# Graph network kernel: second layer gets its bias through turned features, its gathers are shared four to four in every third step, and the last layer likewise with one sum

**Trace summary.** The page is one execution under the profiler, slowest core; times in us unless marked ns, Lnnn a source line. Parts: engine busy times, 40 slices in busy tenths (PEclk is TensorE's granted clock), DMA queues, the critical chain, the costliest instruction groups (busy, mean ns, idle before and its releaser), DMA issues. The chain is left out here.

```text
span 6669.6 us, 149783 instructions
## 1 busy us (share of the span) xinstructions
PE 5497.2 (82%) x42095; PEld 4016.5 (60%) x42095; DVE 5941.2 (89%) x6933; ACT 3096.4 (46%) x5301; POOL 4881.3 (73%) x4609
## 2 busy tenths in 40 slices
PE   6676767677765799996999799979996987968885
PEld 3343433343433577775888588858885987945553
DVE  8999999999999777776999699969997987959996
ACT  5666666666665433333444344434442000025553
POOL 7888777777776677776777677767776776757775
PEclk8989898988897899998999899989998998979998
DMA  5444444444444333333444344434443332322221
GB/s 168 162 161 160 159 158 162 158 162 158 158 158 146 102 105 105 104 105 78 118 116 117 82 117 117 118 82 117 117 118 72 79 71 61 78 39 54 53 53 34
DMA packets 821080, 747.22 MB, mean 112 GB/s; under 512 B 307526, under 2 KB 568513, under 8 KB 820732
## 3 DMA queue, kind: packets, MB, share of 16 engines
q1 hardware_dynamic: 447868, 346.14, 19.6%
q10 hardware_dynamic: 237552, 311.17, 13.2%
q0 software_dynamic: 135568, 88.78, 8.4%
HBM read 427.70 MB, written 317.85 MB: 112 GB/s over the span
## 5 line engine op out<-in xcount | busy, mean ns | idle before, releaser
L617 POOL DMA_INDIRECT xg<-node_table,idx x3166 | 2994.8, 946 | 1154.3 <-issue 881.9
L955 PE MATMUL psum<-kw_sb,arena 128*128 128x256 f32 x6464 | 1734.5, 381 | 0.3 <-DVE arena L1310 0.3
L890 PE MATMUL psum<-arena 128*128 128x144 bf16 x22410 | 1529.3, 227 | 191.4 <-ACT arena L748 124.9
L890 PEld LDWEIGHTS psum<-arena 128*128 128x128 bf16 x22410 | 1447.0, 98 | 299.8 <-issue 242.4
L1319 DVE TENSOR_REDUCE arena<-arena 128x64 f32<-128x1024 f32 x1010 | 1221.6, 1210 | 167.0 <-PE psum L911 166.7
L552 POOL DMA_INDIRECT xg<-in_x_rep,idx x808 | 1142.7, 1414 | 249.9 <-issue 223.1
L1310 DVE TENSOR_TENSOR arena<-psum,xg 128x1024 f32<-128x1024 f32 x1010 | 1222.0, 1210 | 96.3 <-PE psum L957 77.7
L955 PEld LDWEIGHTS psum<-kw_sb,arena 128*128 128x128 f32 x6464 | 1041.8, 191 | 344.2 <-issue 97.8
L826 PE MATMUL psum<-arena,wa_sb 128*128 128x512 f32 x808 | 572.1, 847 | 490.4 <-DVE arena L1097 485.4
L757 ACT COPY arena<-psum 128x128 f32<-128x128 f32 x707 | 185.9, 263 | 1597.1 <-PE psum L932 1577.5
L1121 DVE TENSOR_TENSOR_SCAN arena<-arena 128x1026 f32<-128x1026 f32 x404 | 905.5, 2283 | 0.3 <-issue 0.3
(11 more groups left out here) (216 smaller groups left out, 6105.9 us busy)
## 6 DMA issues: line engine op xcount, KB each, us to landing
softmax_sums<-arena ACTq DMA_DIRECT2D x202, 1024.0 KB, 5.9
arena<-edge_hidden SPq DMA_DIRECT2D x606, 256.0 KB
arena<-start_mask SPq DMA_DIRECT2D x202, 256.0 KB, 3.7
edge_hidden<-arena ACTq DMA_DIRECT2D x202, 256.0 KB
xg<-node_table,idx POOLq DMA_INDIRECT x3166
running_sums<-arena ACTq DMA_DIRECT2D x707, 64.0 KB
arena<-src_key SPq DMA_DIRECT2D x404, 96.0 KB
arena<-ef_parts SPq DMA_DIRECT2D x1212, 21.0 KB
```

The source lines that it names most:

```text
L617: pool.indirect_dma_start(xg3[:, b, k * F:(k + 1) * F], None, tables[p], bass.IndirectOffsetOnAxis(ap=idx3[:, b, k:k + 1], axis=0)).then_i ...
L890: last = te.matmul(ps_g(p, b, k), hot[b][:, (j * m + k) * P:(j * m + k + 1) * P], xs[part][:, j * GF:(j + 1) * GF], start=(j == 0 and part ...
L955: last = te.matmul(o, hb[q][:, k * P:(k + 1) * P], kw3_sb[:, :], start=True, stop=p == 1)
```

**Timings so far.**

- median of 3 runs: 6675.14 us (6670.99 to 6676.27)
- profiled execution: 6671.39 us, span 6669.6 us
- busy, share of the span: PE 82%, PE weight load 60%, DVE 89%, ACT 46%, POOL 73%

**Computes.**

```python
def second(nodes, edge_attr, kW1, kb1, kW2, kb2, kW3, kb3, root_W, root_b, edge_index):
    w = _kernel_net(edge_attr, kW1, kb1, kW2, kb2, kW3, kb3).reshape(-1, 16, 16)   # h @ kW3 + kb3, h has 128 columns
    for i in range(4):
        msg = jnp.einsum('ei,eio->eo', nodes[src], w)
        agg = jax.ops.segment_sum(msg, dst, num_segments=n) * inv_deg
        nodes = jax.nn.gelu(agg + nodes @ root_W[i] + root_b[i])
    return nodes

def last(h, efeat, src, dst, W1, b1, W2, b2, bias, gamma, beta):
    w = (jax.nn.relu(efeat @ W1 + b1) @ W2 + b2).reshape(E, 16, 16)                # 64 hidden columns
    msg = jnp.einsum('ei,eio->eo', h[src], w)
    out = jax.ops.segment_sum(msg, dst, num_segments=N) / jnp.maximum(deg, 1.0)[:, None] + bias
    r = jax.nn.relu(out)
    return batchnorm(r, gamma, beta)
x = _layernorm(x + first(x, ...)); x = _layernorm(x + second(x, ...)); x = _layernorm(x + third(x, ...)); x = _layernorm(x + last(x, ...))
```

**Patch.**

- Phases 2 to 4: the bias matmul of each tile goes; `turn_x`, `copy_xt` and the second matmul of `turn_in` come in as in phase 1, and the turned running sum goes to bank 7. GpSimd's gather and VectorE's pick wait for `xt_ready` as well.
- Phases 2 to 4 and 7: where a step uses buffer 2 (every third), four tiles come by TensorE and four by GpSimd, in place of three and five.
- SyncE: keys are asked for ahead of the indices of the step before, and ahead of the hidden rows (or of ef_parts) of two steps before.
- Phase 7: one `message` for each step over both halves (128x2048 elements) in place of two; ScalarE's copy of the turned sum stands one half step earlier.

```diff
--- before.py
+++ after.py
@@ -62,7 +62,9 @@
 def tiles_by_pe(p, b=0):
     if plain(p):
         return 6 if b == 2 else 5
-    return 2 if p == 1 else 3
+    if p == 1:
+        return 2
+    return 4 if b == 2 else 3
 
 
 def tiles_by_pool(p, b=0):
@@ -289,13 +291,13 @@
         at[0] = 0
 
         hb = [take(CH) for _ in range(3)]
-        prod = [take(2 * CH) for _ in range(2)]
+        prod = take(4 * CH)
         m6 = [take(CH // 2, R6).bitcast(bf16) for _ in range(2)]
         h1 = [take(CH) for _ in range(2)]
         h3 = h1
         keys = [take((6 if b == 2 else 5) * P // 2).bitcast(f16) for b in range(3)]
         hot = [take(NG * (6 if b == 2 else 5) * P // 2).bitcast(bf16) for b in range(3)]
-        apart = take(NG * 3 * P // 2).bitcast(bf16)
+        apart = take(NG * 4 * P // 2).bitcast(bf16)
         picked = take(6 * GF)
         msg = [take(RW) for _ in range(3)]
         run = [take(P) for _ in range(3)]
@@ -325,15 +327,15 @@
         ps_xt = bank(7, RW + P)[:, RW:RW + P]
 
         def ps_out(p):
-            return bank(7, CH)[:, 2 * RW:3 * RW] if p == 1 else bank(5, RW)
+            return bank(5, RW) if plain(p) else bank(7, CH)[:, 2 * RW:3 * RW]
 
         def ps_g(p, b, k):
 
-            first = (((0, 1), (2, 3), (4, 6))[b] if plain(p) else (6,))[k // 3]
+            first = (((0, 1), (2, 3), (4, 6))[b] if plain(p) else (6, 5 if p == L3 else 4))[k // 3]
             return psum[:, first * CH + (k % 3) * GF:first * CH + (k % 3 + 1) * GF]
 
         def ps_picks(p, b, k, n):
-            first = (((0, 1), (2, 3), (4, 6))[b] if plain(p) else (6,))[k // 3]
+            first = (((0, 1), (2, 3), (4, 6))[b] if plain(p) else (6, 5 if p == L3 else 4))[k // 3]
             return psum[:, first * CH:first * CH + n * GF].rearrange("p (k f g) -> p k f g", f=F, g=GROUP)
 
         ps_t, ps_o = bank(4), bank(5)
@@ -519,13 +521,13 @@
                     sp.dma_start(keys[b][:, 0:m * P], key_d[bass.ds(s_ * (R * P) + (R - m) * P, m * P)].partition_broadcast(P))\
                       .then_inc(key_loaded[b], 16)
 
-                stages = [(load_keys, 0, 0), (load_idx, 2 if plain(p) else 0, 0)]
+                stages = [(load_keys, 0, 0), (load_idx, 0 if p == 1 else 2, 0)]
                 if p == 1:
                     stages += [(load_m6, 1, None)]
                 elif p == L3:
-                    stages += [(load_m6, 2, None)]
+                    stages += [(load_m6, 4, None)]
                 elif p < L2:
-                    stages += [(load_hidden, 2, None)]
+                    stages += [(load_hidden, 4, None)]
                 half_steps(sp, stages)
                 if p == 1:
                     for q in range(3):
@@ -610,8 +612,8 @@
                             pool.wait_ge(in_ready, s_ + (steps_before(p) - 2))
                         else:
                             pool.wait_ge(w_free, s_ * 2 + (halves_before(p) - 2))
-                            if p == 1:
-                                pool.wait_ge(xt_ready, s_ - 2)
+                            if p < L2:
+                                pool.wait_ge(xt_ready, s_ + (steps_before(p) - 2))
                     pool.nop(nofuse=True)
                     for k in range(tiles_by_pool(p, b)):
                         pool.indirect_dma_start(
@@ -727,9 +729,8 @@
                 act.dma_start(h2_d[bass.ds(s_ * 2 + h, 1), :, :].rearrange("o p n -> (o p) n"), hb[q]).then_inc(n_stored[q], 16)
 
             def hots_apart(p):
-                m = tiles_by_pe(p)
-
                 def stage(s_, h, b, r):
+                    m = tiles_by_pe(p, b)
                     act.wait_ge(key_loaded[b], (turns(p, r, b) + 1) * 16)
                     if started(s_, 1) or p > 2:
                         act.wait_ge(hot_ready, s_ + steps_before(p))
@@ -757,13 +757,15 @@
                     s.copy(ysum[b], ps_out(p)).then_inc(y_copied, 1)
                 return copy
 
-            def copy_xt(s_, h, b, r):
-                act.wait_ge(xt_ready, s_ + 1)
-                if started(s_, 2):
-                    act.wait_ge(scan_done, s_ - 1)
-                if started(s_, 3):
-                    act.wait_ge(in_ready, s_ - 2)
-                s.copy(xt[b], ps_xt).then_inc(xt_copied, 1)
+            def copy_xt(p):
+                def copy(s_, h, b, r):
+                    act.wait_ge(xt_ready, s_ + steps_before(p) + 1)
+                    if started(s_, 2):
+                        act.wait_ge(scan_done, s_ + (steps_before(p) - 1))
+                    if started(s_, 3):
+                        act.wait_ge(in_ready, s_ + (steps_before(p) - 2))
+                    s.copy(xt[b], ps_xt).then_inc(xt_copied, 1)
+                return copy
 
             def store_y(p):
                 def store(s_, h, b, r):
@@ -776,10 +778,10 @@
             for p in range(1, L2):
                 act.wait_ge(nodes_ready, p)
                 if p == 1:
-                    half_steps(act, [(gelu1, 0, None), (gelu2, 1, None), (store_h2, 2, None), (copy_xt, 6, 0),
+                    half_steps(act, [(gelu1, 0, None), (gelu2, 1, None), (store_h2, 2, None), (copy_xt(p), 6, 0),
                                      (copy_y(p), 10, 0), (store_y(p), 11, 0)])
                 else:
-                    half_steps(act, [(hots_apart(p), 0, 0), (copy_y(p), 10, 0), (hots(p), 1, 0), (store_y(p), 11, 0)])
+                    half_steps(act, [(copy_xt(p), 6, 0), (hots_apart(p), 0, 0), (hots(p), 1, 0), (copy_y(p), 11, 0), (store_y(p), 11, 0)])
                 copy_zt()
                 fn(nodes[:, 0:NF], t1[:, 0:NF], ACT.Gelu_apprx_tanh)
             fn(st[:, 3, :], st[:, 2, :], ACT.Sqrt)
@@ -800,7 +802,7 @@
                     act.wait_ge(w_ready, s_ * 2 + (halves_before(L3) + h - 1))
                 s.activation(h3[h][:, 0:CH // 2], ps_h1[:, 0:CH // 2], ACT.Relu).then_inc(h3_ready, 1)
 
-            half_steps(act, [(relu3, 2, None), (hots_apart(L3), 0, 0), (copy_y(L3), 12, 0), (hots(L3), 1, 0), (store_y(L3), 13, 0)])
+            half_steps(act, [(relu3, 2, None), (hots_apart(L3), 0, 0), (copy_y(L3), 11, 0), (hots(L3), 1, 0), (store_y(L3), 12, 0)])
             fn(fs[:, 3, :], fs[:, 2, :], ACT.Sqrt)
             fn(st[:, 3, :], st[:, 2, :], ACT.Sqrt)
 
@@ -899,27 +901,28 @@
                         pe.wait_ge(pick_done, n + 1)
                         sent = xg3[:, b, :]
                     else:
-                        pe.wait_ge(msg_ready, s_ * 2 + halves_before(p) + 2)
+                        pe.wait_ge(msg_ready, s_ + (halves_before(L3) + 1) if p == L3 else s_ * 2 + halves_before(p) + 2)
                         sent = msg[b]
                     if started(s_, 1) or p > 1:
                         pe.wait_ge(scan_done, n)
-                        if p == 1:
+                        if not plain(p):
                             pe.wait_ge(y_copied, n)
-                    if p == 1:
-                        pe.wait_ge(xt_copied, s_ + 1)
+                    if p < L2:
+                        pe.wait_ge(xt_copied, n + 1)
                         te.matmul(ps_in, sent, ident, start=True, stop=False)
                         te.matmul(ps_in, nw[:, W_EDGE, :], xt[b], start=False, stop=True).then_inc(in_ready, 1)
                     else:
                         te.transpose(ps_in, sent, ident).then_inc(in_ready, 1)
 
-                def turn_x(s_, h, b, r):
-                    pe.wait_ge(xg3_loaded[b], rows_in(1, r, b))
-                    pe.wait_ge(pick_done, s_ + 1)
-                    if started(s_, 1):
-                        pe.wait_ge(xt_copied, s_)
+                def turn_x(s_, h, b, r, p=p):
+                    n = s_ + steps_before(p)
+                    pe.wait_ge(xg3_loaded[b], rows_in(p, r, b))
+                    pe.wait_ge(pick_done, n + 1)
+                    if started(s_, 1) or p > 1:
+                        pe.wait_ge(xt_copied, n)
                     if started(s_, 3):
-                        pe.wait_ge(scan_done, s_ - 2)
-                        pe.wait_ge(y_copied, s_ - 2)
+                        pe.wait_ge(scan_done, n - 2)
+                        pe.wait_ge(y_copied, n - 2)
                     te.transpose(ps_xt, xg3[:, b, :], ident).then_inc(xt_ready, 1)
 
                 def turn_out(s_, h, b, r, p=p):
@@ -927,8 +930,8 @@
                     pe.wait_ge(scan_done, n + 1)
                     if started(s_, 1) or p > 1:
                         pe.wait_ge(y_copied, n)
-                    if p == 1:
-                        pe.wait_ge(xt_copied, min(s_ + 3, S) if isinstance(s_, int) else s_ + 3)
+                    if p < L2:
+                        pe.wait_ge(xt_copied, min(s_ + 3, S) + steps_before(p) if isinstance(s_, int) else n + 3)
                     te.transpose(ps_out(p), run[b], ident).then_inc(out_ready, 1)
 
                 def first(s_, h, b, r):
@@ -952,9 +955,7 @@
                     pe.wait_ge(w_free, s_ * 2 + (halves_before(p) + h + 1))
                     for k in range(TPC):
```

(22 more changed lines are left out.)

**Estimate beforehand.** The prediction took VectorE to bound phases 2 to 4 at 6.13 us a step, saving 30 to 37 us over 303 steps; with 27 us in the last layer, about 61 us less gave 6613 us, range 6597 to 6644.

**Outcome.** Run time went up by 2.2%.

The changed kernel takes 6823.4 us (6822.03 to 6824.44, 4 runs) against 6675.66 us before (4 runs); the ratio is 1.0225, 95% interval 1.0212 to 1.0237. It is 148 us slower.

A forecast was written before the change was run, and what follows sets the result against it.

The forecast's parts named there:

- ScalarE has over 2 us of room in a step: Phases 2 to 4: ScalarE's spare time per step, the reason for giving little chance to the longer chain holding message back.
- the longer chain of turn, copy and turn: Phases 2 to 4: holds message back as in phase 1; if every third step, 0.44 us a step, about 6780 us; slower 0.06.
- TensorE's work from 6.25 to 6.05 us a step, GpSimd's to 5.8 us: Phases 2 to 4: bias matmuls go, turned features and fourth tile add less on TensorE; GpSimd falls to 14/3 gathers.
- VectorE becomes the bound at 6.13 us a step: Phases 2 to 4: VectorE's 5.99 us plus 0.13 us average for the fourth tile; 303 steps give 30 to 37 us.
- Last layer, 27 us less: Last layer: fewer gathers and later pick end a recurring 0.35 us wait; single sum pays half the fourth tile; 0.27 us a step.
- Four tiles in every third step: Phases 2 to 4: adds on average 0.2 us a step on TensorE and 0.13 on VectorE; GpSimd falls to 5.8 us.
- Keys first: Earlier keys take away a ScalarE wait that isn't on the path; no saving was counted for it.

**Why the prediction was wrong.**

The kernel was forecast 61 us faster and came out 148 us slower. The main cause: the change closed a loop of waits over ScalarE, TensorE and VectorE in phases 2 to 4. The step there was forecast to fall from 6.25 to 6.13 us; it rose to 6.84 us, 180 us in all by the end of the second layer. With the turned features moved to a PSUM bank of their own, so that their copy no longer waits for VectorE's running sum, the step was 6.03 us and the kernel took 6576.3 us, 247 us less than with the change as it was made. With no more than ScalarE's copy of the turned features and the first part of its hots swapped, which takes 1.6 to 1.95 us out of the loop, it took 6632.7 us, 191 us less for the same work and the same waits.

**How the loop comes about.** Turned messages, turned features and turned sums share bank 7. The copy of the turned features waits for the running sum of two steps before, which reads the same bank; the turn of the next features waits for the copy of the turned sum, for the same reason. On ScalarE the two copies stand on either side of the hots (1.63 + 1.25 us, with four tiles 1.95 + 1.57 us); so the turn comes only when the hots are made. On TensorE the weights (1.9 us) and one-hot matmuls (1.85 us, with four tiles 2.4 us) stand behind the turn; VectorE's pick stands behind these and the running sum behind the pick. In the trace the round took 13.13 us for two steps with three tiles and 14.66 us with four. The Trainium skill's page "PSUM — Partial Sum Buffer", section "PSUM bank collisions raise a hardware error", says that two engines may not touch one bank in the same quadrant at a time, reads against reads included, and that a kernel has to guard a bank with semaphores, whatever columns are touched. By that rule the waits can't be dropped while the three share bank 7, and another bank frees them. Every kernel here keeps such waits, so no run shows a collision; what the runs show is what the waits cost, 247 us.

**"ScalarE has over 2 us of room in a step."** With this the prediction set the longer chain of turn, copy and turn aside and left its cost out of the sum, and this is the step that failed. The room is there (ScalarE was busy 249 us in 500 us of phase 2), but it is spent waiting: for 252.6 us of that window the copy of the turned features waited for the running sum, and the hots and the copy of the turned sum stand behind it in ScalarE's order. The room did not take ScalarE's work out of the round, which cost 0.59 us a step over the kernel before. The prediction named this kind of slower outcome, with 6780 us, and gave slower 0.06, because it checked each engine's load in one step and not what a round of waits over two steps adds up to. It had also looked for the wait in the place where phase 1 has it (the message sum, 1.7 us a step); in phases 2 to 4 it was VectorE's pick that waited, 36.9 us in 500, and TensorE's turn, 30.7 us.

**TensorE's work from 6.25 to 6.05 us a step, GpSimd's to 5.8 us.** Both hold. With the turned features in a bank of their own the step is 6.03 us and TensorE is busy 499.87 us of 500, so its work is not over 6.03 us. GpSimd waited there 15.3 us in 500 for `scale` to free a buffer, 0.18 us a step, which leaves 5.85 us.

**VectorE becomes the bound at 6.13 us a step.** The engine was right once the loop was cut, the size too high by 0.10 us: 6.03 us at 500.00 us busy of 500. That kernel was 93 us faster than the one before, where 61 were forecast for the change. The product of the fourth tile took 297 ns, and the sum 742 against 593 ns, as forecast. The forecast started from the 5.99 us that VectorE was busy in a step before. With the loop cut, a step of three tiles takes 5.91 us from one running sum to the next; two instructions that follow at once overlap by some 0.1 us. In the kernel before, one sum in each step had a wait behind it (1.46 us from its start to the next one's, in place of 1.13), so its last 0.08 us counted as busy time of its own. That makes 5.99.

**Last layer, 27 us less.** Right in kind, too small in size, and the total is close in part by luck. The step fell by 0.37 us, from 6.41 to 6.04, where 0.27 was forecast: 37 us from the first to the last product. Some 8 us were lost outside of these steps, between the second layer's end and the last layer's start and behind its last product; no run says why. That left 29 us. The pick's wait for the one-hot matmuls fell from 42.7 to 14.9 us in 500, and 13.4 us of what is left are two waits and not one in each step. The long sum took 2274 ns against 2 x 1209.

**Four tiles in every third step.** They were to relieve GpSimd for 0.2 us a step on TensorE. With the loop in place they cost 0.29 us a step, since the fourth tile lengthens the hots, the one-hot matmuls and the pick, which are all in the loop: with three tiles in every step of phases 2 to 4 the kernel took 6734.4 us, 89 us less than the changed one but still above the kernel before. With the bias of phases 2 to 4 added as before, and so no loop, TensorE was full at 6.44 us a step in place of 6.25, and the kernel took 6692.5 us.

**Keys first.** ScalarE waited 63.9 us for keys in 500 before and 0.1 us after. Before, TensorE was full and didn't wait for ScalarE, so nothing was to be won by it alone. It wasn't undone by itself, so its share is not shown.

**What to carry to other kernels.**

When a change adds a hand-over between engines to a software pipeline, write down every wait that it carries, also those that guard a shared PSUM bank, and follow each round back to where it began: add the work that stands between two waits in each engine's order, and divide by the steps that the round advances. Here that was 13.1 us for two steps and 14.7 with the fourth tile, 6.8 us a step, while the engines' work fitted in 6.03 us. If no engine is full in a stretch, look for such a round in the trace. Here another bank for one small tile cut it, and a short copy placed behind long work of its engine, and not ahead of it, shortened it.

**What the runs showed of the hardware.**

VectorE's instructions overlap where nothing holds them up. These two are from phase 2 of the kernel with the turned features in a bank of their own:

```profile
3305.30 1.23 DVE L1322 TENSOR_REDUCE arena<-arena 128x64 f32<-128x1024 f32 x1
...
3306.42 0.49 DVE L1334 TENSOR_TENSOR_SCAN arena<-arena,psum 128x128 f32<-128x128 f32 x1
```

The sum lasts 1.23 us, and the running sum behind it starts after 1.12. In this stretch the durations read 15 to 22 ns longer than in the kernel before (a product 1227 against 1212 ns on average), and yet the step was shorter, 6.03 us, than the busy time of a step before plus the added work, 6.12 us. Busy time taken from a stretch with waits was about 0.1 us too much as a lower bound for the step; the distances from start to start, where no wait lies between, add up to it.
